# Two attentions in another order on five engines, and another pair of banks for the first shifted scores of the second element

## The chip, the cores and the metric

The kernel runs on the 8 cores of one Trainium2 chip. Each core works on 2 of the 16 images, and the cores don't talk to each other. The metric is the device time of the slowest core in microseconds, the median of 3 runs. Each core has TensorE (PE, matrix products into PSUM), VectorE (DVE), ScalarE (ACT), GpSimd (POOL) and SyncE (SP, which issues DMAs). PSUM has 8 banks of 128 partitions x 512 float32.

## The reference

A convolutional LSTM over the rows of the image, a spatial mixing by two reflected matrices, and then two transformer layers on the 256 positions of an image as tokens (C = 96 channels). The change lies in the two layers:

```python
t = _to_tokens(x)
t = t + _L2_attn_ref(_ln_t(t), L2_attn_Wq, ...)
t = t + _L2_ffn_ref(_ln_t(t), L2_ffn_gate_w, ...)
t = t + _L3_attn_ref(_ln_t(t), L3_attn_wk, ...)
t = t + _L3_ffn_ref(_ln_t(t), L3_ffn_gate_w, ...)

# attention, 6 heads of 16
scores = jnp.where(causal, q @ k / scale, -jnp.inf)
weights = jax.nn.softmax(scores, axis=-1)
ctx = weights @ v
return ctx @ Wo + bo

# experts, 4 of which the 2 with the largest gate count
probs = jax.nn.softmax(x @ gate_w + gate_b, axis=-1)
masked = probs * mask
masked = masked / (jnp.sum(masked, axis=-1, keepdims=True) + 1e-09)
h = jax.nn.gelu(x @ w1 + b1, approximate=False)
out = sum over e of masked[e] * (h @ w2 + b2)
```

## The kernel before

The two images of a core are "element" 0 and 1 (`b` in the code), the layers are `l` = 0 and 1 (called layer 1 and layer 2 here). The kernel names every engine's instructions in a list of its own, in the order in which they run; engines wait for each other by semaphores, and a wait holds up all that stands behind it on that engine. There is no scheduler. Each element owns four PSUM banks (`own_bank(b, 0..3)`), and most of the order follows from which bank is free.

An attention of one element goes through these steps. `transpose_tokens` (TensorE, L687) turns the normalised tokens, `round_tokens` (ScalarE, L433) or `round_here` (VectorE, L1179) rounds them to `xh`, and `split_tokens` (L1184) takes the rest, `xl`. `project_qk` (L699 to L703) makes queries and keys for a pair `j` of heads, `round_qk` (ScalarE, L442, `neg_high`) and `split_qk` (VectorE, L1189) split them. `scores` (L737 to L746) multiplies them and `reduce_scores` (VectorE, L1196, `blk_max`) takes the largest of each block, `make_shift` (L1203) joins them, `transpose_shift` (L755) and `copy_shift` (ScalarE, L453) bring them to the other layout. `shifted_scores` (L776 to L792) multiplies keys and queries once more, transposed, and subtracts the shift, so that `exp` (ScalarE, L457) can be taken; `project_v` (L720) and `copy_v` (L448) make the values. `weighted_values` (L801, three heads each), `copy_pv` (L462, `pv_sb`), `transpose_pv` (L811), `normalise_heads` (VectorE, L1209 and L1213), `transpose_heads` (L817), `copy_heads` (L467, `heads_T`), `project_heads` (L823) and `add_attention` (L1220) end it. `scores(l, b, 1)` writes banks 2 and 3, in which the second and third pair's queries and keys lay, so it waits until all three `split_qk` of that element are done.

Before the experts come `norm_stats`, a power on GpSimd (L336), `norm_apply` (L1173) and `transpose_tokens`, then `start_experts` (L848 to L852, with the gates between), the gates' steps on VectorE (L1241 to L1265, in four parts named `differences`, `shares`, `ranks`, `weights`, with powers on GpSimd, L342, between the first two), Gelu on ScalarE (L474) and `expert_out` (L867) in 12 steps `i` per element, and `add_expert` (L1281). The experts of element 0 run while element 1's attention ends, those of element 1 while element 0's next attention begins. `low_part` (L1031), `round_b2` (L1054) and `split_b2` (L1059) prepare weights on VectorE where there is room. `keep_warm` (L544) is a number of matmuls on zeros that nobody reads.

## Time and profile before

| | |
|---|---|
| median of 3 runs | 144.34 us (144.22 to 144.40) |
| the profiled execution | 144.98 us |
| its span on the slowest core | 143.2 us (all cores: 141.7 to 143.2) |
| busy: TensorE, VectorE, ScalarE, GpSimd | 134.8, 92.4, 80.1, 19.9 us |
| LSTM and mixing | up to about 46 us |
| layer 1: attention, experts | about 46 to 68, 68 to 98 us |
| layer 2: attention, experts | about 92 to 115, 115 to 140 us |

Stretches are in microseconds of the profiled core's span. TensorE is busy for most of it, and a part of that is fillers: 91 matmuls of `keep_warm` have 29.5 us. So its busy share says little; what counts is where it waits, and what stands ahead of the instruction that somebody waits for. A row of a timeline gives start, duration and how many instructions of a form it merges; a bracket gives idle time ahead of it and who ended it.

### The profile page before, as it was taken

How to read it: one execution, taken by the hardware profiler on the slowest of the kernel's cores; microseconds unless marked ns; L12 is line 12 of the kernel's file. 1: busy time of each engine (PE TensorE's matmuls, PEld its weight loads, DVE VectorE, ACT ScalarE, POOL GpSimd, SP SyncE). 2: the span in 40 equal slices, each digit the busy share in tenths (PEclk: the TensorE clock that was granted, in tenths of full speed). 3: DMA queues.
4: the chain of work that ended last, by engine and by line, in shares of the span. 5: the costliest groups of instructions: out<-in, count | busy, mean ns of one | idle time of the engine just before them, and what ended most of it. 6: DMA issues, size and time to landing. Idle time of an engine off the chain costs nothing.

```text
span 143.2 us, 3641 instructions; the slowest of 8 cores (141.7 to 143.2 us)
## 1 busy us (share of the span) xinstructions
PE 134.8 (94%) x1417; PEld 111.5 (78%) x1417; DVE 92.4 (65%) x364; ACT 80.1 (56%) x224; POOL 19.9 (14%) x40
## 2 busy tenths in 40 slices
PE   6899999999898999999989999999999998999992
PEld 5577767776565888677789899989677768999991
DVE  3157767758798697594368967798277444843811
ACT  4034647777692748458454455783762765455442
POOL 7812000000013000001311050000100113014000
PEclk9999999999999999999999999999999999999999
DMA  3999991000000000000000000000000000000001
GB/s 82 182 293 310 305 368 52 7 0 5 0 0 0 2 5 0 0 5 0 0 0 5 0 0 2 5 0 2 0 5 0 0 5 0 0 0 5 0 0 55
DMA packets 1632, 6.08 MB, mean 42 GB/s; under 512 B 224, under 2 KB 656, under 8 KB 1360
## 3 DMA queue, kind: packets, MB, share of 16 engines
q1 hardware_dynamic: 1344, 5.58, 12.7%
q10 hardware_dynamic: 272, 0.28, 0.7%
q8 instruction: 11, 0.18, 0.6%
q14 instruction: 5, 0.04, 0.1%
HBM read 5.66 MB, written 0.20 MB: 41 GB/s over the span
## 4 chain that ended last, share of the span: by engine, by line
PE 71%; DVE 15%; ACT 5%; DMA 4%; issue 2%; POOL 1%; DVEq 0%
PE psum L867 14%; PE psum L544 9%; PE psum L848 5%; PE psum L579 5%; PE psum L801 4%; PE psum L852 4%; PE psum L849 4%; DMA image<-in_x 4%; DVE blk_max L1196 3%; PE psum L699 2%; ACT neg_high L442 2%; PE psum L776 2%; PE psum L561 2%; PE psum L737 2%; PE psum L700 1%
## 5 line engine op out<-in xcount | busy, mean ns | idle before, releaser
L544 PE MATMUL psum<-idle 128*128 128x512 f32 (+1 forms) x91 | 29.5, 442 | 1.2 <-DVE idle L991 1.2
L474 ACT ACTIVATE act_h<-psum,ffn_w 128x256 f32<-128x256 f32 x48 | 20.9, 471 | 16.9 <-PE psum L852 16.6
L867 PE MATMUL psum<-ffn_w,act_h 128*128 128x96 f32 x192 | 26.6, 272 | 0.0
L867 PEld LDWEIGHTS psum<-ffn_w,act_h 128*128 128x128 f32 x192 | 24.3, 191 | 0.1
L544 PEld LDWEIGHTS psum<-idle 128*128 128x128 f32 x91 | 16.9, 205 | 5.8 <-issue 1.8
L848 PE MATMUL psum<-xh,w_high 128*128 128x256 f32 x48 | 15.8, 329 | 0.3
L852 PE MATMUL psum<-xl,w_high 128*128 128x256 f32 x48 | 13.8, 287 | 0.2 <-DVE xl L1184 0.2
L336 POOL TENSOR_TENSOR ln_rstd<-ln_var,half_neg 128x2 f32<-128x2 f32 x8 | 5.6, 699 | 59.5 <-DVE ln_var L1168 59.2
L849 PE MATMUL psum<-xh,w_low 128*128 128x256 f32 x48 | 13.4, 280 | 0.0
L579 PEld LDWEIGHTS psum<-hid,lstm_w 112*48 112x48 f32 x240 | 9.4, 124 | 4.8 <-DVE hid L1118 4.4
L1196 DVE TENSOR_REDUCE blk_max<-psum 128x6 f32<-128x768 f32 x12 | 11.3, 952 | 2.7 <-PE psum L746 2.7
L442 ACT ACTIVATE neg_high<-psum,const 112x256 fp32r<-112x256 f32 x24 | 9.5, 477 | 4.3 <-PE psum L703 4.2
L457 ACT ACTIVATE probs_T<-psum 128x384 f32<-128x384 f32 x24 | 9.9, 497 | 3.3 <-PE psum L792 3.3
L579 PE MATMUL psum<-hid,lstm_w 112*48 112x32 f32 x240 | 11.2, 211 | 0.7 <-issue 0.3
L1281 DVE SCALAR_TENSOR_TENSOR tok<-psum,gate,tok 128x96 f32<-128x96 f32 x28 | 7.6, 313 | 5.1 <-PE psum L867 4.7
L1189 DVE TENSOR_TENSOR qk_split<-psum,neg_high 112x512 fp32r<-112x512 f32 x12 | 8.1, 689 | 4.0 <-ACT neg_high L442 3.8
L848 PEld LDWEIGHTS psum<-xh,w_high 128*128 128x128 f32 x48 | 9.1, 190 | 1.6 <-issue 1.5
L852 PEld LDWEIGHTS psum<-xl,w_high 128*128 128x128 f32 x48 | 9.0, 188 | 0.6 <-DVE xl L1184 0.4
L849 PEld LDWEIGHTS psum<-xh,w_low 128*128 128x128 f32 x48 | 9.1, 190 | 0.0
L342 POOL TENSOR_TENSOR g_exp<-euler,g_diff 128x8 f32<-128x8 f32 x4 | 6.5, 1636 | 18.4 <-DVE g_diff L1244 18.4
L384 ACT ACTIVATE zero_gf<-psum 112x32 f32<-112x32 f32 x16 | 3.2, 200 | 9.6 <-PE psum L579 5.9
L579 PE MATMUL psum<-hid,ws_mid 112*48 112x32 f32 x120 | 7.9, 209 | 0.0
(182 smaller groups left out, 282.5 us busy)
## 6 DMA issues: line engine op xcount, KB each, us to landing
ffn_w<-in_ffn SPq DMA_DIRECT2D x2, 1544.0 KB, 16.8
att_w<-in_att SPq DMA_DIRECT2D x2, 432.0 KB, 12.3
const<-in_const SPq DMA_DIRECT2D x1, 761.5 KB, 8.1
lstm_w<-in_lstm SPq DMA_DIRECT2D x1, 252.4 KB, 6.0
lstm_w<-in_lstm SPq DMA_DIRECT2D x1, 252.0 KB, 4.4
image<-in_x ACTq DMA_DIRECT2D x1, 192.0 KB, 5.4
out<-out_sb SPq DMA_DIRECT2D x1, 96.0 KB, 1.7
ws_mid<-in_lstm SPq DMA_DIRECT2D x1, 48.0 KB, 5.8
```

The lines of the kernel that those rows point to most:

```text
L442: last = nc.scalar.activation(neg_high[:, b, j, a, :], own_bank(b, QK[j])[0:GM, a * T:(a + 1) * T], ACT.Copy, scale=neg)
L457: nc.scalar.activation(probs_T[:, b, h, :], shifted_bank(b, h // 2, h % 2)[:, 0:3 * HALF], ACT.Exp, scale=QK_SCALE[l]).then_inc(exp_done[b ...
L474: nc.scalar.activation(act_h[:, b, i % 4, :], hidden_out(b, i), ACT.Gelu, bias=part(ffn_w[l], FFN_AT, "b1")[:, i:i + 1]).then_inc(gelu_don ...
L544: mm(bank[at][:, 0:n], idle[:, 0:HALF], idle[:, 0:n], start=True, stop=True)
L579: last = mm(gate_out(r, q)[:, :, 0, :], taps[tap][:, q, :], hid[:, r, :, tap:tap + W], start=False, stop=tap == 2, skip_group_check=True)
L848: mm(out, w1_high[l][:, w], xh[:, cols], start=True, stop=False)
L849: mm(out, w1_low[l][:, w], xh[:, cols], start=False, stop=False)
L852: mm(out, w1_high[l][:, w], xl[:, cols], start=False, stop=True).then_inc(h_mm[b], 1)
L867: last = mm(out[:, t, :], act_h[:, b, i % 4, t * HALF:(t + 1) * HALF], part(ffn_w[l], FFN_AT, "w2")[:, i * C:(i + 1) * C], start=False, st ...
L1189: tt(qk_split[:, b, j, :, :].rearrange("p a t -> p (a t)"), own_bank(b, QK[j])[0:GM, :], neg_high[:, b, j, :, :].rearrange("p a t -> p (a ...
L1196: nc.vector.tensor_reduce(blk_max[:, b, 2 * j:2 * j + 2, :], pair, AX.X, ALU.max).then_inc(s_max[b], 1)
L1281: last = stt((last_tok if final else tok)[:, at, :], out[:, t, :], gate_scalar[:, at, e, :], tok[:, at, :], ALU.mult, ALU.add)
```

## The change

It moves work on TensorE, ScalarE and VectorE in both attentions, and changes one bank. By part:

- `shifted_bank`: the first shifted pair of element 1 (`j` = 0) goes to element 0's banks 0 and 1; so far the third pair went to element 0's banks 1 and 2. `shifted_scores` is cut into `shifted_products` and `subtract_shift`. The products of element 1's first pair wait for element 0's six exponentials in place of element 1's three reductions; the third pair no longer waits for `pv_copied[0]`.
- Layer 1, TensorE: element 1's second and third scores each go ahead of a group of element 0's weighted values; element 1's `project_v` goes ahead of `transpose_pv(0)`; the first shifted products go ahead of `transpose_heads(0)`. Both groups of element 1's weighted values and `transpose_pv(0, 1)` go ahead of `transpose_tokens(1, 0)`, out of the experts; two of four fillers there go. ScalarE's `copy_pv(0, 1)` goes ahead of the table load for Gelu.
- Layer 1, VectorE: `round_b2(0)` and `low_part(0, 1, 2)` stand between reductions, `split_b2(0)` behind `norm_stats`, `round_b2(1)` behind `norm_apply(1, 1)`.
- Between the layers: the second and third scores of element 0 come earlier among the last experts, `project_v(1, 0)` behind them; the third shifted pair and a group of weighted values of element 0 stand around `transpose_tokens(2, 1)`, and two fillers go. Element 1's tokens are rounded by VectorE in place of ScalarE.
- Layer 2: on all three engines, element 0's steps stand ahead of element 1's where both are open.

```diff
@@ -266,7 +266,7 @@
 def shifted_bank(b, j, a):
-    return own_bank(0, HIDDEN[a]) if b and j == NJ - 1 else own_bank(b, SCORES[j][a])
+    return own_bank(0 if j == 0 else b, SCORES[j][a])
@@ -491,19 +491,22 @@
         else:
-            for j in range(NJ):
-                round_qk(l, 1, j)
+            round_qk(l, 1, 0)
+            round_qk(l, 1, 1)
             copy_pv(l, 0)
+            round_qk(l, 1, 2)
+            copy_heads(l, 0)
             copy_v(l, 1)
-            copy_heads(l, 0)
             copy_shift(l, 1)
...
             exp(l, 1, h)
+        if l == 0:
+            copy_pv(l, 1)
         load_table(2 * l + 2, ACT.Gelu)
...
             gelu(l, 0, i)
-            if i == 0:
+            if i == 0 and l:
                 copy_pv(l, 1)
@@ -519,12 +522,10 @@
             load_table(2 * l + 3, ACT.Exp)
+            copy_shift(l + 1, 0)
             copy_v(l + 1, 0)
-            copy_shift(l + 1, 0)
             for h in range(NH):
                 exp(l + 1, 0, h)
-                if h == 3:
-                    round_tokens(2 * l + 2, 1)
     act.wait_ge(outT_mm, 1)
@@ -756,15 +757,19 @@
     def shifted_scores(l, b, j):
-
-        pe.wait_ge(s_max[b], NJ * (l + 1))
+        shifted_products(l, b, j)
+        subtract_shift(l, b, j)
+
+    def shifted_products(l, b, j):
+
+        if j == 0 and b:
+            pe.wait_ge(exp_done[0], NH * (l + 1))
+        else:
+            pe.wait_ge(s_max[b], NJ * (l + 1))
         if j == 1:
...
             pe.wait_ge(exp_done[b], NH * l + 2)
-        if j == 2 and b:
-            pe.wait_ge(exp_done[0], NH * (l + 1))
-            pe.wait_ge(pv_copied[0], l + 1)
@@ -785,8 +790,11 @@
                    skip_group_check=True)
+
+    def subtract_shift(l, b, j):
         if j == 0:
             pe.wait_ge(shiftT_copied[b], l + 1)
+        out = [shifted_bank(b, j, a) for a in range(2)]
         for a in range(2):
@@ -897,37 +905,41 @@
             shifted_scores(l, 0, 2)
+            scores(l, 1, 1)
             weighted_values(l, 0, 0)
-            scores(l, 1, 1)
+            scores(l, 1, 2)
             weighted_values(l, 0, 1)
-            scores(l, 1, 2)
+            project_v(l, 1)
             transpose_pv(l, 0)
-            project_v(l, 1)
             transpose_shift(l, 1)
+            shifted_products(l, 1, 0)
             transpose_heads(l, 0)
-            shifted_scores(l, 1, 0)
+            subtract_shift(l, 1, 0)
             project_heads(l, 0)
...
         else:
-            for j in range(NJ):
-                project_qk(l, 1, j)
-            weighted_values(l, 0, 0)
+            project_qk(l, 1, 0)
+            project_qk(l, 1, 1)
+            weighted_values(l, 0, 1)
+            project_qk(l, 1, 2)
             scores(l, 1, 0)
-            weighted_values(l, 0, 1)
+            transpose_pv(l, 0)
             scores(l, 1, 1)
-            transpose_pv(l, 0)
+            transpose_heads(l, 0)
             scores(l, 1, 2)
+            project_heads(l, 0)
             project_v(l, 1)
-            transpose_heads(l, 0)
-            keep_warm(HIDDEN[0], 1)
+            shifted_products(l, 1, 0)
             transpose_shift(l, 1)
-            project_heads(l, 0)
-            shifted_scores(l, 1, 0)
+            subtract_shift(l, 1, 0)
             shifted_scores(l, 1, 1)
...
         weighted_values(l, 1, 0)
-        keep_warm(TOK, (4, 1)[l])
+        if l == 0:
+            weighted_values(l, 1, 1)
+            transpose_pv(l, 1)
+        keep_warm(TOK, (2, 1)[l])
         transpose_tokens(2 * l + 1, 0)
@@ -935,9 +947,10 @@
         start_experts(l, 0)
-        weighted_values(l, 1, 1)
+        if l:
+            weighted_values(l, 1, 1)
         for i in range(NI):
-            if i == 1:
+            if i == 1 and l:
                 transpose_pv(l, 1)
@@ -959,21 +972,22 @@
                     project_qk(l + 1, 0, i - 5)
-                if i in (8, 9, 10):
-                    scores(l + 1, 0, i - 8)
-                if i == 11:
-                    project_v(l + 1, 0)
+                if i == 8:
+                    scores(l + 1, 0, 0)
             if i % 2 == 0 and i + 2 < NI:
...
                 expert_hidden(l, 1, i + 3)
+            if i in (8, 9) and l + 1 < LAYERS:
+                scores(l + 1, 0, i - 7)
             expert_out(l, 1, i)
...
             transpose_shift(l + 1, 0)
+            project_v(l + 1, 0)
             shifted_scores(l + 1, 0, 0)
             shifted_scores(l + 1, 0, 1)
-            keep_warm(NBANKS + HIDDEN[1], 2)
+            shifted_scores(l + 1, 0, 2)
             transpose_tokens(2 * l + 2, 1)
-            shifted_scores(l + 1, 0, 2)
+            weighted_values(l + 1, 0, 0)
     pe.wait_ge(y_added[0], NE * LAYERS)
@@ -1055,7 +1069,7 @@
-        dve.wait_ge(b2_rounded, LAYERS)
+        dve.wait_ge(b2_rounded, l + 1)
         stt(b2_split[0:2, l, :, :].rearrange("p e d -> p (e d)"), b2_high[:, l, :].bitcast(F32),
@@ -1310,26 +1324,29 @@
             low_part(0, 1, 3)
+            round_b2(0)
             reduce_scores(l, 1, 0)
             reduce_scores(l, 1, 1)
+            low_part(0, 1, 2)
             reduce_scores(l, 1, 2)
...
             normalise_heads(l, 0)
-            low_part(0, 1, 2)
-            round_b2(0)
-            round_b2(1)
-            split_b2(0)
         else:
+            round_here(first, 1)
             split_tokens(first, 1)
-            for j in range(NJ):
-                split_qk(l, 1, j)
+            low_part(1, 1, 3)
+            split_qk(l, 1, 0)
+            split_qk(l, 1, 1)
             reduce_scores(l, 1, 0)
+            split_qk(l, 1, 2)
+            normalise_heads(l, 0)
             reduce_scores(l, 1, 1)
-            normalise_heads(l, 0)
             reduce_scores(l, 1, 2)
...
         norm_stats(first + 1, 0)
+        if l == 0:
+            split_b2(0)
         norm_apply(first + 1, 0)
@@ -1344,6 +1361,7 @@
         if l == 0:
+            round_b2(1)
             split_b2(1)
@@ -1372,12 +1390,10 @@
             reduce_scores(l + 1, 0, 0)
-        add_expert(l, 1, 2)
-        if l + 1 < LAYERS:
             reduce_scores(l + 1, 0, 1)
-            low_part(1, 1, 3)
             reduce_scores(l + 1, 0, 2)
             make_shift(l + 1, 0)
+        add_expert(l, 1, 2)
         add_expert(l, 1, 3)
...
```

On TensorE in layer 1, from the second and third shifted pair's end to the experts, this stood before (L801 weighted values, L544 fillers, L687 tokens, L848 the first expert; `exp_done1` is element 1's exponentials):

```order
L801 MATMUL psum<-probs_T,vals 32x256 [waits exp_done1]
L801 MATMUL psum<-probs_T,vals 32x256 x2
L801 MATMUL psum<-probs_T,vals 32x128 x3
L544 MATMUL psum<-idle 128x512 x4
L687 MATMUL psum<-const,ln_x 96x128 [waits ln_done0]
L687 MATMUL psum<-const,ln_x 96x128
L544 MATMUL psum<-idle 128x512 x2
L848 MATMUL psum<-xh,w1_high0 128x256 [waits b2_done,xh_done0,w_split,exp_done1]
```

and on TensorE at the same place this stands now (L809 weighted values, L819 `transpose_pv`, L545 and L688 as L544 and L687; the first expert follows):

```order
L809 MATMUL psum<-probs_T,vals 32x256 [waits exp_done1]
L809 MATMUL psum<-probs_T,vals 32x256 x2
L809 MATMUL psum<-probs_T,vals 32x128 x3
L809 MATMUL psum<-probs_T,vals 32x256 [waits exp_done1]
L809 MATMUL psum<-probs_T,vals 32x256 x2
L809 MATMUL psum<-probs_T,vals 32x128 x3
L819 MATMUL psum<-const,pv_sb 128x96 [waits exp_done1,pv_copied1]
L819 MATMUL psum<-const,pv_sb 128x96 x3
L545 MATMUL psum<-idle 128x512 x2
L688 MATMUL psum<-const,ln_x 96x128 [waits ln_done0]
L688 MATMUL psum<-const,ln_x 96x128
L545 MATMUL psum<-idle 128x512 x2
```

The second group of weighted values and the transposition of the values moved ahead of the tokens; two fillers are gone.

On TensorE in layer 2, from element 1's second scores to its shift, this stood before (L737 to L746 scores, L720 to L722 `project_v`, L817 heads, L755 shift, L823 `project_heads`):

```order
L737 MATMUL psum<-qk_split 128x128 [waits s_max1]
L737 MATMUL psum<-qk_split 128x128
L740 MATMUL psum<-qk_split 128x256 x2
L746 MATMUL psum<-mask_s,mask_t 128x2x64 x4
L720 MATMUL psum<-qkv_high1,xh 128x96 [waits s_max1]
...
L817 MATMUL psum<-const,heads 96x128 [waits heads_done0]
L817 MATMUL psum<-const,heads 96x128
L544 MATMUL psum<-idle 128x512
L755 MATMUL psum<-const,shift 128x128 [waits shift_done1]
L755 MATMUL psum<-const,shift 128x128 x2
L823 MATMUL psum<-att_w1,heads_T 128x96 [waits headsT_copied0]
```

and on TensorE at the same place this stands now (L825 heads, L738 scores, L831 `project_heads`, L721 `project_v`, L781 to L790 shifted products, L756 shift):

```order
L825 MATMUL psum<-const,heads 96x128 [waits heads_done0]
L825 MATMUL psum<-const,heads 96x128
L738 MATMUL psum<-qk_split 128x128 [waits s_max1]
...
L831 MATMUL psum<-att_w1,heads_T 128x96 [waits headsT_copied0]
L831 MATMUL psum<-att_w1,heads_T 128x96
L721 MATMUL psum<-qkv_high1,xh 128x96 [waits s_max1]
...
L781 MATMUL psum<-qk_split 128x256 [waits exp_done0]
L781 MATMUL psum<-qk_split 128x256
L783 MATMUL psum<-qk_split 128x128 x2
L790 MATMUL psum<-mask_t,mask_a 128x2x64 x4
L756 MATMUL psum<-const,shift 128x128 [waits shift_done1]
L756 MATMUL psum<-const,shift 128x128 x2
```

`transpose_heads` and `project_heads` moved ahead, and the first shifted products now stand ahead of the shift's transposition, with `project_heads` and `project_v`.

On VectorE in layer 2, element 1's splits (`qk_split`) and reductions (`blk_max`) and element 0's heads stood like this:

```order
L1184 TENSOR_TENSOR xl<-psum,xh 96x256 [waits xh_done1]
L1189 TENSOR_TENSOR qk_split<-psum,neg_high 112x512 [waits qk_rounded1] x3
L1196 TENSOR_REDUCE blk_max<-psum 128x6 [waits s_mm1] x2
L1209 RECIPROCAL den<-psum 128x12 [waits pvT_mm0]
L1213 TENSOR_TENSOR heads<-psum,den 128x2x48 [waits den_done0]
L1213 TENSOR_TENSOR heads<-psum,den 128x2x48
L1196 TENSOR_REDUCE blk_max<-psum 128x6 [waits s_mm1]
L1203 COPY shift<-blk_max 128x2x3 [waits s_max1]
```

and on VectorE at the same place they stand like this now (L1198 is `split_tokens`, L1045 to L1049 `low_part`, L1203 `split_qk`, L1210 `reduce_scores`):

```order
L1198 TENSOR_TENSOR xl<-psum,xh 96x256 [waits xh_done1]
L1045 TENSOR_TENSOR w1_low1<-ffn_w1,w1_high1 128x516 [waits w_rounded]
L1048 CAST gw_split1<-w1_high1 128x4
L1049 TENSOR_TENSOR gw_split1<-ffn_w1,w1_high1 128x4
L1203 TENSOR_TENSOR qk_split<-psum,neg_high 112x512 [waits qk_rounded1] x2
L1210 TENSOR_REDUCE blk_max<-psum 128x6 [waits s_mm1]
L1203 TENSOR_TENSOR qk_split<-psum,neg_high 112x512 [waits qk_rounded1]
L1223 RECIPROCAL den<-psum 128x12 [waits pvT_mm0]
L1227 TENSOR_TENSOR heads<-psum,den 128x2x48 [waits den_done0]
L1227 TENSOR_TENSOR heads<-psum,den 128x2x48
L1210 TENSOR_REDUCE blk_max<-psum 128x6 [waits s_mm1] x2
```

The first reduction moved ahead of the third split, the heads ahead of the second reduction, and `low_part` came in ahead of the splits.

## Rows read from the trace of the kernel before

**Rows 1.** The page: its first line, and the granted clock in 40 slices.

```profile
span 143.2 us, 3641 instructions; the slowest of 8 cores (141.7 to 143.2 us)
...
PEclk9999999999999999999999999999999999999999
```

**Rows 2.** Timeline of TensorE, layer 1: start us, us, engine, line, operation, count, [idle before].

```profile
59.03 0.85 PE L801 MATMUL psum<-probs_T,vals 128*32 128x256 f32 x12
...
60.58 0.55 PE L811 MATMUL psum<-const,pv_sb 96*128 96x96 f32 x4
60.91 0.29 PE L720 MATMUL psum<-qkv_high,xh 128*128 128x96 f32 x1
...
63.58 0.69 PE L823 MATMUL psum<-att_w,heads_T 97*128 97x96 f32 x4
...
66.45 1.20 PE L544 MATMUL psum<-idle 128*128 128x512 f32 x4
67.49 0.38 PE L687 MATMUL psum<-const,ln_x 128*96 128x128 f32 x2
...
73.43 0.42 PE L817 MATMUL psum<-const,heads 128*96 128x128 f32 x2 [0.40 <-DVE heads L1213]
```

**Rows 3.** Timeline of ScalarE, layer 1.

```profile
59.94 0.59 ACT L462 ACTIVATE pv_sb<-psum 96x512 f32<-96x512 f32 x1 [1.35 <-PE psum L801]
...
62.87 0.38 ACT L467 ACTIVATE heads_T<-psum 96x256 f32<-96x256 f32 x1
...
65.13 1.64 ACT L457 ACTIVATE probs_T<-psum 128x384 f32<-128x384 f32 x4 [0.56 <-PE psum L792]
```

**Rows 4.** Timeline of VectorE, layer 1.

```profile
61.67 0.23 DVE L1209 RECIPROCAL den<-psum 128x12 f32<-128x12 f32 x1
...
62.87 0.61 DVE L1054 CAST b_high<-ffn_w 2x384 fp32r<-2x384 f32 x2
...
73.29 0.15 DVE L1248 TENSOR_REDUCE g_sum<-g_exp 128x2 f32<-128x8 f32 x1
```

**Rows 5.** Timeline of GpSimd, layer 1: the gates' powers for element 0.

```profile
70.45 1.64 POOL L342 TENSOR_TENSOR g_exp<-euler,g_diff 128x8 f32<-128x8 f32 x1 [4.07 <-DVE g_diff L1244]
```

**Rows 6.** The chain that ended last, from 80 us: start us, us, what.

```profile
80.04 0.43 PE psum L867 x4
...
80.56 0.54 DVE tok L1281 x2
...
82.16 0.38 PE psum L852
```

**Rows 7.** Timeline of TensorE, layer 2's attention.

```profile
101.42 0.42 PE L687 MATMUL psum<-const,ln_x 128*96 128x128 f32 x2 [0.27 <-DVE ln_x L1173]
...
102.60 0.37 PE L699 MATMUL psum<-xh,qkv_high 128*112 128x256 f32 x1
...
105.67 0.33 PE L737 MATMUL psum<-qk_split 48*128 48x128 f32 x2
...
106.27 0.85 PE L801 MATMUL psum<-probs_T,vals 128*32 128x256 f32 x12
107.05 0.33 PE L737 MATMUL psum<-qk_split 48*128 48x128 f32 x2
...
110.52 0.55 PE L755 MATMUL psum<-const,shift 128*128 128x128 f32 x3 [0.25 <-DVE shift L1204]
...
114.77 0.38 PE L687 MATMUL psum<-const,ln_x 128*96 128x128 f32 x2
```

**Rows 8.** Timeline of ScalarE, layer 2's attention, element 1.

```profile
111.10 0.49 ACT L453 ACTIVATE shift_T<-psum 128x384 fp32r<-128x384 f32 x1 [0.66 <-PE psum L755]
...
112.34 2.41 ACT L457 ACTIVATE probs_T<-psum 128x384 f32<-128x384 f32 x6 [0.75 <-PE psum L792]
```

**Rows 9.** Timeline of VectorE, layer 2's attention, element 1.

```profile
104.54 2.15 DVE L1189 TENSOR_TENSOR qk_split<-psum,neg_high 112x512 fp32r<-112x512 f32 x3 [1.82 <-ACT neg_high L442]
...
107.77 0.96 DVE L1196 TENSOR_REDUCE blk_max<-psum 128x6 f32<-128x768 f32 x1 [0.21 <-PE psum L746]
```

## The prediction

> **What bounds the kernel now.** I read the page first, then the timelines of TensorE, ScalarE, VectorE and GpSimd over the two attentions, then the chain of waits where the second element enters layer 1's experts. The span is 143.2 us and the granted clock is full in all 40 slices [rows 1], so a late matmul here is late because of what it waits for or what stands ahead of it, and each engine runs its list in the order in which it is written. Three things matter.
>
> First, in layer 1 element 0's tokens are transposed at 67.49, straight behind one group of element 1's weighted values and four fillers [rows 2]. From there a long chain runs through the gates: GpSimd's powers start at 70.45 and take 1.64 [rows 5], VectorE goes on with the shares at 73.29 [rows 4].
>
> Second, VectorE is then the engine that decides at 82.16: TensorE's matmul on element 1's low tokens waits for `xl`, and the chain of waits enters VectorE only at 80.56, from an expert product of 80.04 [rows 6]. Both engines are late there by almost the same amount.
>
> Third, in layer 2 element 1's chain decides: reductions at 107.77 and after, transposed shift at 110.52, exponentials at 112.34, and at 114.77 the transposition of element 0's tokens behind element 1's weighted values [rows 7 to 9].
>
> **Layer 1, element 0's values.** Ahead of `copy_pv(0)` TensorE used to have values, scores, values; it now has scores, values, scores, values. A block of scores costs 0.60 (105.67 to 106.27), a block of values 0.78 (106.27 to 107.05) [rows 7]. One block of scores more is at most +0.60; the first block of scores follows other work of the same shape and wins about 0.1 back, so +0.5: `pv_sb` at 60.4 instead of 59.94 [rows 3]. The transposition of the values moves from 60.58 to about 61.1 and ends 0.55 later, at 61.65 [rows 2]. VectorE used to take it only at 61.67, because it was still reducing [rows 4]. So the delay eats a slack of 0.5 and element 0's heads come when they came.
>
> **Layer 1, element 1's exponentials.** The first shifted pair is now multiplied ahead of `transpose_heads`, so only its subtraction is left behind the shift's copy. The later pairs stand behind `project_heads`, which ran at 63.58 behind that pair [rows 2], though `heads_T` was copied at 62.87 + 0.38 = 63.25 [rows 3]. At 63.30 it is 0.28 earlier. The last four exponentials ran from 65.13 to 66.77 [rows 3], now to 66.5 (bounds: 66.25 if the whole first pair's lead is kept, 66.8 if none is).
>
> **Layer 1, the tokens.** New ahead of `transpose_tokens(1, 0)` stand `weighted_values(0, 1, 1)` and `transpose_pv(0, 1)`; two of four fillers go. The values start when the last exponential is done, 66.55. The copy follows 0.91 later (59.03 to 59.94), takes 0.59, and TensorE follows after 0.05 (60.53 to 60.58) [rows 2, 3]: 66.55 + 0.91 + 0.59 + 0.05 = 68.1. The four transposes cost 0.33 (60.58 to 60.91), two fillers at 0.26 (four from 66.45 to 67.49) another 0.5 [rows 2]: the tokens are transposed at **68.9, 1.4 later than 67.49** (bounds 1.1 and 1.7). The table load of Gelu, now behind the copy, ends before the first Gelu can start and costs nothing.
>
> The powers are ready at 70.45 + 1.64 + 1.4 = 73.5 [rows 5]. The shares, until now at 73.29 because VectorE first normalised element 1's heads, then start at 73.5: only **+0.2**. VectorE runs from there to `xl` without a pause worth naming. `round_b2(1)` is now in that run; two such casts took 0.61 [rows 4], so one is **+0.3**. That makes 0.5, of which about 0.1 to 0.2 is given back, because VectorE had to wait for TensorE at 80.56 [rows 6] and TensorE is no later now: **`xl` comes 0.4 late (bounds 0.1 and 0.7)**.
>
> TensorE itself loses 1.4 at the tokens and is rid of 0.78 + 0.33 in the expert stretch, and of the wait of 0.40 ahead of the heads at 73.43 [rows 2]. It is between 0.3 late and 0.5 early at 82, in either case ahead of `xl`. So the work moved out of the experts becomes a longer wait at the place of 82.16. From there to layer 2 TensorE has no listed wait, so nothing catches up the 0.4.
>
> **Between the layers.** `project_v(1, 0)` moves behind the last expert product, so that element 1's last expert is added about 0.6 earlier; but its tokens are now transposed behind the third shifted pair, which waits for the second exponential. I take the transposition at 101.4 as before (bounds 0.3 either way). Rounding on VectorE instead of ScalarE and taking `low_part(1, 1, 3)` into VectorE's pause of 1.82 [rows 9] I cost at nothing: VectorE has no other work there. If that pause were filled the cast would cost 0.4. `split_b2(0)` runs while GpSimd computes a power; nothing waits for it before the experts.
>
> **Layer 2, element 1's scores.** From the transposes to the first projection it was 1.18 with a shifted pair in it [rows 7]; now there are 0.3 and a block of values of 0.78. The other block of values moves from behind the projections to between them. The first scores of element 1 stay at 105.7 (105.67 before). The change is on VectorE: three splits ran as one stretch from 104.54 to 106.69 [rows 9], and now the first reduction stands ahead of the third split. It can start 0.72 after the scores (107.05 to 107.77 [rows 7, 9]), at 106.4, and takes 0.96; the third split, 0.7, ends at 108.05. The second scores write the banks that this split reads, so TensorE has them at **108.1 instead of 107.05**. VectorE normalises element 0's heads in that gap, so it then reduces twice in a row: 108.1 + 0.72 + 2 x 0.96 = 110.75, with two small operations 110.95. The shift was transposed at 110.52 behind a wait of 0.25 on VectorE [rows 7]. Now it can be at 111.0; but `project_heads`, `project_v` and the first shifted products stand ahead of it, which I put at 111.45 (bounds 111.0 and 111.7).
>
> The shift's copy starts 0.58 after its transposition and takes 0.49 [rows 7, 8]; the subtraction follows in 0.05, the first exponential 0.45 after that: 111.45 + 1.57 = **113.0 instead of 112.34, +0.7** (bounds +0.2 and +1.0). The new banks would let the first shifted products run before the last reduction; here TensorE reaches them when all reductions are done, so they gain nothing and stand ahead of the transposition. Exponentials to token transposes took 2.43 (112.34 to 114.77) in an order that stays [rows 7, 8], so element 0's tokens are at 115.5. Element 0's projection, some 0.5 earlier, gains nothing: its tokens are still transposed behind element 1's values. Behind that the programs are the same to the end.
>
> **The sum.** 0.4 + 0.7 = +1.1 on a span of 143.2 [rows 1]. The profiled execution took 144.98, 1.78 outside the span and 0.64 above the median of 144.34; on the median the forecast is 144.34 + 1.1 = **145.45**. The terms' bounds give 144.34 + 0.1 + 0.2 = 144.65 and 144.34 + 0.7 + 1.0 = 146.05.
>
> **Rivals.**
> 1. *TensorE's own time decides: faster.* Five fillers go (two in layer 1, two between the layers, one in layer 2), 0.26 each, 1.3 in all [rows 2]. If they delay what stands behind them, the time is 144.34 - 1.3 = 143.0. For it: the four fillers at 66.45 do hold back the tokens. Against it: where the others stood, TensorE still waited behind them, 0.27 at 101.42 and 0.25 at 110.52 [rows 7]. It decides if the new waits at 82 and 107 come to less than 1.3; I count 0.9 and 1.05 at least. Chance 0.10.
> 2. *VectorE keeps up in layer 1: no change.* If `xl` is there by 82.1 after all, TensorE's lead of up to 0.5 counts: 144.34 - 0.5 + 0.7 = 144.55. For it: VectorE and TensorE are nearly tied at 80.56 [rows 6]. Against: +0.2 and +0.3 both stand on the run that ends there. Chance 0.12.
> 3. *The clock falls.* The new waits, about 1.2 at 82 and 1.0 at 107, are longer than any listed wait of TensorE in these stretches (0.40 at 73.43 [rows 2]). The trace has only the upper level of 2.4 GHz, so the price has no row: between nothing and one slice of 143.2 / 40 = 3.6 run at 1.2 GHz, which costs another 3.6, 149.0 in all. Chance 0.04. The Trainium skill ("TensorE: Matmul & The Clock Gate", section "Why this matters for your kernels") says that idle gaps between bursts of matmuls bring the half clock back if they are long enough; no run here shows it.
>
> **How the numbers follow.** The forecast has 0.74, the rivals 0.10, 0.12 and 0.04. Within 0.2% is 144.05 to 144.63, about what a measurement of this kernel can tell from no change: rival 2 lies in it, with a little of the forecast's lower tail, 0.13. Faster is rival 1 and a remnant, 0.11. Slower is the rest, 0.76. The range leaves out rivals 1 and 3 and the tails, and reaches to rival 2: 144.4 to 146.2.
>
> **What would show it.** Right: element 0's tokens transposed near 68.9 and shares near 73.5; a wait of over 1 us on `xl` before element 1's first expert matmul, 0.4 later; in layer 2 a wait near 1 us of TensorE ahead of element 1's second scores, on the third split; the first exponential of element 1 about 0.7 later, counted from its projections. Wrong: `xl` no later than 82.2 of the old scale (rival 2), no wait on the third split, or a granted clock below full in any slice.

## The result and the profile after

The changed kernel takes 150.06 and 150.87 us; the kernel before, run beside it, 144.37 (median of 4). The ratio is 1.041, 95% interval 1.035 to 1.048: some 6 us slower, where 1.1 was forecast and 146.2 was the upper end. Runs more than 1.5% above the fastest of their kernel, or with one die (four of the eight cores) over 1% longer than the other at a lower clock, stand in no time and no count here unless it says all runs; of the changed kernel these are 153.21 and 172.53. The profiled execution is the one of 150.87. Its page, by the lines of [rows 1]:

```profile
span 149.0 us, 3629 instructions; the slowest of 8 cores (146.9 to 149.0 us)
...
PEclk9999999999999999999999999999955559999999
```

The granted clock stands at 5 tenths, the level of 1.2 GHz, in four slices from about 108 to 122 us; nothing like it is in [rows 1]. Every core has such a stretch:

```profile
core 0: 147.5 us, clock 0.962
...
core 3: 147.9 us, clock 0.963
core 4: 148.4 us, clock 0.953
...
core 7: 149.0 us, clock 0.954
```

A core's clock of the trace starts with its first instruction, and the first 50 us vary by some 1.5 us from core to core. To compare kernels I count from a **mark**: the start of the transposition of element 0's shift in layer 1. In the kernel before, core 7, it is this row of TensorE's timeline:

```profile
54.21 0.53 PE L755 MATMUL psum<-const,shift 128*128 128x128 f32 x3
```

Counted from it, the same point of the same program lies within 0.1 us on the cores at full clock. (Line numbers are those of each kernel.) So 67.49 and 101.42 and 114.77 of [rows 2, 7] are 13.28, 47.21 and 60.56. TensorE of the changed kernel, core 7, layer 1 (start, duration, engine, line, operation, and in brackets the wait):

```profile
53.67 0.53 PE L756 MATMUL psum<-const,shift 128*128 128x128 f32 x3
...
65.97 0.85 PE L809 MATMUL psum<-probs_T,vals 128*32 128x256 f32 x12 [0.30 <-ACT probs_T L457]
67.53 0.55 PE L819 MATMUL psum<-const,pv_sb 96*128 96x96 f32 x4 [0.70 <-ACT pv_sb L462]
67.86 0.71 PE L545 MATMUL psum<-idle 128*128 128x512 f32 x2
68.41 0.38 PE L688 MATMUL psum<-const,ln_x 128*96 128x128 f32 x2
...
82.10 0.39 PE L860 MATMUL psum<-xl,w_high 128*128 128x256 f32 x1 [1.09 <-DVE xl L1198]
```

Element 0's tokens are at 14.74, 1.46 later than before; element 1's low tokens are met at 28.43 after a wait of 1.09, where [rows 6] give 82.16 - 54.21 = 27.95: 0.48 later. In layer 2, the same core:

```profile
101.35 0.42 PE L688 MATMUL psum<-const,ln_x 128*96 128x128 f32 x2
...
105.75 0.33 PE L738 MATMUL psum<-qk_split 48*128 48x128 f32 x2
...
106.35 0.55 PE L819 MATMUL psum<-const,pv_sb 96*128 96x96 f32 x4
108.08 0.33 PE L738 MATMUL psum<-qk_split 48*128 48x128 f32 x2 [1.17 <-DVE qk_split L1203]
...
108.71 0.66 PE L825 MATMUL psum<-const,heads 128*96 128x128 f32 x2
109.30 0.47 PE L738 MATMUL psum<-qk_split 48*128 48x128 f32 x2
...
110.35 1.17 PE L831 MATMUL psum<-att_w,heads_T 97*128 97x96 f32 x4
...
120.16 0.63 PE L688 MATMUL psum<-const,ln_x 128*96 128x128 f32 x2
```

The wait of 1.17 ahead of element 1's second scores stands in the place and in about the length that was forecast. Right behind it the durations grow: a block of scores lasts 0.63 (108.08 to 108.71) and the next 1.05 (109.30 to 110.35), the transposed tokens 0.63 where [rows 7] have 0.38. The stretches of the same core (us, TensorE's busy time and instructions, granted clock, DMA share, GB/s):

```profile
102.00:105.00 3.00, 3.00 (x37) 1.00 0.02 5
105.00:108.00 3.00, 1.90 (x18) 1.00 0.00 0
108.00:111.00 3.00, 2.92 (x21) 0.60 0.00 0
111.00:114.00 3.00, 3.00 (x19) 0.50 0.00 0
...
120.00:123.00 3.00, 3.00 (x15) 0.63 0.00 0
123.00:130.00 7.00, 6.60 (x64) 1.00 0.01 2
```

Element 0's tokens come at 120.16 - 53.67 = 66.49 from the mark, 5.93 later than before.

### The profile page after: what moved, and what is told of

It reads as the page before. It is cut to its first block, busy times and chain, and to the rows that moved or that the text cites. A ratio compares the mean times of both kernels' runs of the same rounds, so it can differ in the third digit from the quotient of the medians.

```text
span 149.0 us, 3629 instructions; the slowest of 8 cores (146.9 to 149.0 us)
## 1 busy us (share of the span) xinstructions
PE 138.0 (93%) x1412; PEld 114.5 (77%) x1412; DVE 92.6 (62%) x365; ACT 80.2 (54%) x223; POOL 20.2 (14%) x40
## 4 chain that ended last, share of the span: by engine, by line
PE 69%; DVE 15%; ACT 6%; DMA 4%; issue 3%; POOL 2%; DVEq 0%
PE psum L875 11%; PE psum L545 9%; PE psum L580 5%; PE psum L809 4%; PE psum L856 4%; DMA lstm_w<-in_lstm 4%; PE psum L860 3%; PE psum L857 3%; PE psum L800 2%; PE psum L781 2%; PE psum L790 2%; PE psum L700 2%; ACT probs_T L457 2%; PE psum L738 2%; ACT neg_high L442 2%
## 5 line engine op out<-in xcount | busy, mean ns | idle before, releaser
L545 PE MATMUL psum<-idle 128*128 128x512 f32 (+1 forms) x86 | 28.6, 452 | 1.2 <-DVE idle L1005 1.2
L875 PE MATMUL psum<-ffn_w,act_h 128*128 128x96 f32 x192 | 26.1, 272 | 0.0
L545 PEld LDWEIGHTS psum<-idle 128*128 128x128 f32 x86 | 16.4, 211 | 5.5 <-issue 1.6
L1210 DVE TENSOR_REDUCE blk_max<-psum 128x6 f32<-128x768 f32 x12 | 11.4, 955 | 2.6 <-PE psum L747 2.5
L1203 DVE TENSOR_TENSOR qk_split<-psum,neg_high 112x512 fp32r<-112x512 f32 x12 | 8.1, 689 | 3.1 <-ACT neg_high L442 3.0
```

What stands on the lines that cost most here:

```text
L545: mm(bank[at][:, 0:n], idle[:, 0:HALF], idle[:, 0:n], start=True, stop=True)
L875: last = mm(out[:, t, :], act_h[:, b, i % 4, t * HALF:(t + 1) * HALF], part(ffn_w[l], FFN_AT, "w2")[:, i * C:(i + 1) * C], start=False, st ...
L1203: tt(qk_split[:, b, j, :, :].rearrange("p a t -> p (a t)"), own_bank(b, QK[j])[0:GM, :], neg_high[:, b, j, :, :].rearrange("p a t -> p (a ...
L1210: nc.vector.tensor_reduce(blk_max[:, b, 2 * j:2 * j + 2, :], pair, AX.X, ALU.max).then_inc(s_max[b], 1)
```

## The experiments

All times are beside the kernel before, which had 144.3 to 144.5 in every batch. "Fallen" is a core whose mean granted clock is below 0.99; the kernel before has 0 of 344 such cores. The rows from four fillers to the third split ran on one chip, the last row on another, and those between them on a third; the kernel before keeps its clock on all three.

| kernel | us | ratio, 95% | fallen cores |
|---|---|---|---|
| changed kernel | 150.06, 150.87 | 1.041 (1.035 to 1.048) | 16 of 16 |
| four fillers in the wait | 147.95 | 1.027 (1.017 to 1.037) | 10 of 24 |
| layer 1's part alone | 145.27 | 1.006 (1.002 to 1.010) | 2 of 72 |
| layer 2's part alone | 151.03 | 1.045 (1.038 to 1.052) | 31 of 32 |
| third split first again | 151.48 | 1.047 (1.035 to 1.060) | 16 of 16 |
| seven fillers in two waits | 146.69 | 1.016 (1.013 to 1.019) | 6 of 32 |
| before, without five fillers | 145.24 (1 run) | none | 3 of 8 |
| part between the layers alone | 143.79 | 0.995 (0.993 to 0.997) | 0 of 56 |
| layer 1's part, cast moved back | 144.5 (1 run) | none | 0 of 8 |
| between the layers, two fillers fewer | 143.39 | 0.993 (0.992 to 0.994) | 0 of 48 |
| before, one line of VectorE moved | 148.72 | none | 3 of 16 |
| the same, three fillers in its wait | 145.24 | 1.007 (1.005 to 1.008) | 0 of 40 |

And from the mark, on cores at full clock (core 0; before and the changed kernel core 7): element 0's tokens in layer 1 (A), element 1's low tokens in layer 1 (B), element 1's tokens for layer 2 (C), element 0's tokens behind layer 2's attention (D), each at the start of TensorE's instruction.

| kernel | A | B | C | D |
|---|---|---|---|---|
| before | 13.28 | 27.95 | 47.21 | 60.56 |
| changed (clock falls ahead of D) | 14.74 | 28.43 | 47.68 | 66.49 |
| four fillers in the wait | 14.74 | 28.43 | 47.67 | 61.85 |
| layer 1's part alone | 14.75 | 28.45 | 47.73 | 61.09 |
| layer 2's part alone | 13.28 | 27.94 | 47.20 | 61.37 |
| between the layers alone | 13.27 | 27.95 | 46.63 | 59.99 |
| layer 1's part, cast moved back | 14.74 | 28.05 | 47.34 | 60.70 |
| between the layers, two fillers fewer | 12.83 | 27.56 | 46.20 | 59.55 |
| one line of VectorE moved | 13.27 | 27.94 | 47.23 | 61.53 |

The theory at the start: the new order costs about 1.1 us, and the rest is the clock, which falls behind the wait of 1.17. The rivals: it falls for another reason (layer 1's wait, the fillers taken out), or the order itself costs all of it.

**Four fillers in the wait.**

```diff
                     transpose_pv(l, 0)
+                    keep_warm(HIDDEN[0], 4)
                     scores(l, 1, 1)
```

> The changed kernel with four fillers (512 columns each, 0.26 us each) on TensorE straight ahead of element 1's second scores in layer 2, where TensorE waits 1.17 us; nothing else. Theory (the new order costs 1.1 us by itself, and the wait of 1.17 us lets the granted clock fall to 1.2 GHz): granted clock 1.00 from 105 to 125, about 145.5 us (145.0 to 146.0). Rival A (the clock falls for another reason, the thin work of the whole attention or the earlier wait of 1.09 us on the low tokens in layer 1): the clock still falls, about 150.5.

It lies between the two: 10 of 24 cores fall instead of all, and the other cores show what the order costs: 61.85 - 60.56 = 1.29 at D. But the clock still falls on some. Core 1, its stretches and some of its rows:

```profile
107.00:110.00 3.00, 2.88 (x30) 1.00 0.00 0
110.00:113.00 3.00, 2.42 (x18) 0.54 0.00 0
```

```profile
107.12 0.33 PE L738 MATMUL psum<-qk_split 48*128 48x128 f32 x2 [0.21 <-DVE qk_split L1204]
...
110.22 0.61 PE L790 MATMUL psum<-mask_t,mask_a 64*128 64x128 f32 x4
...
112.24 0.69 PE L800 MATMUL psum<-shift_T,neg_sel 64*128 64x384 f32 x2 [0.58 <-ACT shift_T L453]
```

and core 5:

```profile
110.74 0.39 PE L790 MATMUL psum<-mask_t,mask_a 64*128 64x128 f32 x4
...
112.18 0.44 PE L800 MATMUL psum<-shift_T,neg_sel 64*128 64x384 f32 x2 [0.58 <-ACT shift_T L453]
...
112.74 0.64 PE L790 MATMUL psum<-mask_t,mask_a 64*128 64x128 f32 x4
```

So the one wait is not all. TensorE waits a second time, 0.58 for the shift's copy: in the kernel before `project_heads` and the first shifted products stood in that place, and the change has moved them ahead of the shift's transposition. On core 5 the matmuls on the masks take 0.39 ahead of that wait and 0.64 behind it, so the clock falls there. On core 1 they take 0.61 already ahead of it: there the clock is down with only 0.21 left of the first wait, and no run shows what brought it down.

**Each part alone.** Both kernels carry the new banks; the first has layer 1's edits, the second those between the layers and in layer 2.

```diff
...
+                if l == 0:
+                    weighted_values(l, 1, 1)
+                    transpose_pv(l, 1)
-                keep_warm(TOK, (4, 1)[l])
+                keep_warm(TOK, (2, 1)[l])
...
```

> Only layer 1's part of the change (with the new banks); between the layers and in layer 2 everything stands as before. Theory: the wait of about 1.1 us on element 1's low tokens near 82 is there, the granted clock stays at 1.00 in all slices, and the time is before plus 0.4 to 0.5: 144.8. Rival A (that wait or the two missing fillers of layer 1 cause the fall): the clock falls in layer 2 here too, 149 or more. Rival B (layer 1's part costs nothing by itself): 144.3.

As the theory had it in the trace: B is 0.50 late and D 0.53. In time it is 0.9 (0.3 to 1.4), more than forecast, with 0.5 inside the interval. The wait on the low tokens is there, and it is nearly harmless to the clock: 2 of 72 cores.

```diff
...
-                    for j in range(NJ):
-                        project_qk(l, 1, j)
-                    weighted_values(l, 0, 0)
+                    project_qk(l, 1, 0)
+                    project_qk(l, 1, 1)
+                    weighted_values(l, 0, 1)
+                    project_qk(l, 1, 2)
                     scores(l, 1, 0)
-                    weighted_values(l, 0, 1)
+                    transpose_pv(l, 0)
                     scores(l, 1, 1)
...
```

> Only the part of the change between the layers and in layer 2 (with the new banks); layer 1 stands as before. Theory: the wait of about 1.2 us ahead of element 1's second scores is there, the granted clock falls to 0.50 behind it for about 13 us, about 150.0 us. Rival A (layer 1's part is needed for the fall): clock 1.00 throughout, 145.1.

31 of 32 cores fall: layer 2's part is enough. The one core that does not (core 0 of the profiled run) shows what this order costs by itself:

```profile
52.80 0.53 PE L754 MATMUL psum<-const,shift 128*128 128x128 f32 x3
...
106.72 0.33 PE L736 MATMUL psum<-qk_split 48*128 48x128 f32 x2 [1.17 <-DVE qk_split L1196]
...
114.17 0.38 PE L686 MATMUL psum<-const,ln_x 128*96 128x128 f32 x2
```

114.17 - 52.80 = 61.37, that is 0.81 later than before. And 0.53 of layer 1's part with 0.81 of this one makes 1.34, the 1.29 of the kernel with fillers: the terms add up.

**The third split first again.**

```diff
                     split_qk(l, 1, 1)
+                    split_qk(l, 1, 2)
                     reduce_scores(l, 1, 0)
-                    split_qk(l, 1, 2)
                     normalise_heads(l, 0)
```

> The changed kernel with one line of VectorE's list moved in layer 2: element 1's third split ahead of its first reduction, as before the change. Theory: TensorE's wait ahead of the second scores shrinks from 1.17 to 0.4 or less, the second scores come about 0.8 earlier, the granted clock stays at 1.00, and the time is 144.9 (layer 1's 0.5 stays, layer 2's 0.7 goes almost whole). Rival A (the thin work around it is enough, whatever the wait): the clock falls as before, about 149.8.

A miss: every core falls. The lists of TensorE and VectorE show why the one wait did not go but became two (core 7):

```profile
106.82 0.33 PE L738 MATMUL psum<-qk_split 48*128 48x128 f32 x2 [0.64 <-DVE qk_split L1203]
...
108.28 0.66 PE L825 MATMUL psum<-const,heads 128*96 128x128 f32 x2 [0.79 <-DVE heads L1227]
```

```profile
106.07 0.69 DVE L1203 TENSOR_TENSOR qk_split<-psum,neg_high 112x512 fp32r<-112x512 f32 x1 [0.95 <-ACT neg_high L442]
```

The third split itself waits 0.95 for ScalarE's rounding of the third pair, whose projection the change has moved behind a block of values, and element 0's heads now come behind a longer stretch of VectorE. No single wait of this stretch is over 0.8, and yet the clock falls. The theory had to be widened from the longest wait to the whole stretch from 105 to 113 with all its waits.

**Seven fillers in two waits**: five in the first, two ahead of the subtraction that waits for the shift's copy.

```diff
+                    keep_warm(HIDDEN[0], 5)
                     scores(l, 1, 1)
...
                     transpose_shift(l, 1)
+                    keep_warm(HIDDEN[1], 2)
                     subtract_shift(l, 1, 0)
```

> The changed kernel with five fillers ahead of element 1's second scores in layer 2 and two more between the transposition of element 1's shift and its subtraction, where TensorE waits 0.58 us for the shift's copy. Theory (the granted clock falls behind a stretch in which TensorE works thinly and waits, and each filled wait counts): fewer cores fall than with four fillers in one place, 0 to 2 of 8 per run, undisturbed runs at 145.6 us, and cores at full clock have element 1's layer 2 tokens 1.3 us later than before, counted from the first transposed shift. Rival (the fall has nothing to do with how much TensorE did there): as many cores fall as in the changed kernel, 150.5.

In the profiled run no core falls in layer 2 any more (on another chip than the kernel with four fillers), D stays at 61.84 (core 0), and the time comes down to 146.69, above the 145.6 expected. What is left in that run is smaller and lies elsewhere: core 6 falls in layer 1, behind its wait for the low tokens, which this kernel leaves open, and loses 1.6 us there.

```profile
81.21 0.38 PE L860 MATMUL psum<-xl,w_high 128*128 128x256 f32 x1 [1.10 <-DVE xl L1200]
```

```profile
79.00:81.00 2.00, 1.11 (x10) 1.00 0.00 0
81.00:83.00 2.00, 1.79 (x14) 0.94 0.00 0
83.00:85.00 2.00, 2.00 (x12) 0.50 0.00 0
```

**The kernel before without the five fillers that the change takes out.**

```diff
-                    keep_warm(HIDDEN[0], 1)
...
-                keep_warm(TOK, (4, 1)[l])
+                keep_warm(TOK, (2, 1)[l])
...
-                    keep_warm(NBANKS + HIDDEN[1], 2)
```

> The kernel before without the five fillers that the change removes (two of four ahead of layer 1's tokens, two between the layers, one in layer 2's attention); every other instruction as before. Theory: the fillers stood where TensorE would have waited anyway but for the two in layer 1, the granted clock stays at 1.00 because the blocks of values still stand between the scores, 144.0 to 144.3 us. Rival 1 of the prediction (the fillers hold back what stands behind them): 143.0. Rival A (the missing fillers alone let the clock fall): 148 or more.

Cores at full clock are 0.41 earlier at D (60.15), not 1.3, and the clock does fall on some cores, as the last rival had it. All four runs, 145.24 to 150.24, have three to five fallen cores; in that of the table three stand at 0.988. The rows are from the run of 149.37, in which four fell, two in each of two places where a filler stood. Core 1, between the layers, first where it waits:

```profile
99.85 0.42 PE L687 MATMUL psum<-const,ln_x 128*96 128x128 f32 x2 [0.94 <-DVE ln_x L1171]
...
101.03 0.52 PE L699 MATMUL psum<-xh,qkv_high 128*112 128x256 f32 x1
```

```profile
98.00:101.00 3.00, 2.06 (x24) 1.00 0.01 3
101.00:104.00 3.00, 3.00 (x16) 0.52 0.00 0
```

and core 3 ahead of the shift's transposition in layer 2, which lasts 0.90 here and 0.55 in [rows 7]:

```profile
109.12 0.90 PE L755 MATMUL psum<-const,shift 128*128 128x128 f32 x3 [0.49 <-DVE shift L1202]
```

So these fillers were not idle ballast: with them the two waits are 0.27 and 0.25 [rows 7].

**One line of VectorE alone, and the same with its wait filled.** This pair bears most on the cause. In the kernel before only the first reduction goes ahead of the third split; blocks of values, scores and filler stay.

```diff
-                    for j in range(NJ):
-                        split_qk(l, 1, j)
+                    split_qk(l, 1, 0)
+                    split_qk(l, 1, 1)
                     reduce_scores(l, 1, 0)
+                    split_qk(l, 1, 2)
                     reduce_scores(l, 1, 1)
```

> The kernel before with one line of VectorE's list moved: in layer 2 element 1's first reduction stands ahead of its third split, as in the change; the blocks of values, the scores and the filler stay where they were. Theory 1 (this line is the cost of layer 2's order): element 1's second scores wait for the third split behind a block of values, about 1.0 us, and element 0's layer 2 tokens are transposed 0.8 to 1.0 us later, at 61.4 to 61.6 counted from the first transposed shift (60.56 before). Theory 2 on the clock (what counts is how much TensorE does in the whole stretch): at most half of the cores fall below 0.99, 145.2 to 147 us in runs where one falls. Rival (one wait of about 1 us is enough by itself): as many fall as in layer 2's part, nearly all, 150 us.

TensorE waits 0.87 us, and D is at 61.53 on cores at full clock: 0.97 later, so this line is more than the whole cost of layer 2's order (0.81), and the rest of that part gives 0.16 back. In all five runs one to three cores fall (11 of 40), fewer than half, and since the slowest core is the time, every run takes 148.61 to 148.75. I had put a run with one fallen core at 147 at most. Core 0, at full clock, by its mark of 52.73, and the stretches of core 2, which falls:

```profile
106.55 0.33 PE L737 MATMUL psum<-qk_split 48*128 48x128 f32 x2 [0.87 <-DVE qk_split L1189]
...
114.26 0.38 PE L687 MATMUL psum<-const,ln_x 128*96 128x128 f32 x2
```

```profile
107.00:110.00 3.00, 2.66 (x27) 0.95 0.00 0
110.00:113.00 3.00, 3.00 (x16) 0.50 0.00 0
```

Then three fillers in that wait, and nothing else:

```diff
                     weighted_values(l, 0, 1)
+                    keep_warm(HIDDEN[0], 3)
                     scores(l, 1, 1)
```

> The kernel of the run before (before's order, but with element 1's first reduction ahead of its third split in layer 2) with three fillers of 0.26 us in the wait of 0.87 us that this makes on TensorE ahead of element 1's second scores. The second scores come when they came. Theory (the wait itself lets the granted clock fall; the order costs 0.97 us): no core below 0.99, element 0's layer 2 tokens at 61.5 counted from the first transposed shift, 145.35 us (145.2 to 145.6). Rival (the clock falls for the late chain behind it, whatever fills the wait): 148.7 as without the fillers.

```profile
106.21 0.97 PE L544 MATMUL psum<-idle 128*128 128x512 f32 x3
107.16 0.33 PE L737 MATMUL psum<-qk_split 48*128 48x128 f32 x2
...
114.88 0.38 PE L687 MATMUL psum<-const,ln_x 128*96 128x128 f32 x2
```

The scores come no earlier and D stays (114.88, less the mark at 53.36, is 61.52), so every dependence is as late as without the fillers. No core falls in any of six runs (one of which took 148.45 with every clock full), and the time is 145.24, ratio 1.007: the order's 0.97 us and nothing more. By this pair the other 3.5 us come from TensorE's idleness in the wait and not from the late chain behind it. One gap is left: the two kernels ran on different chips, and no run has both on one.

**Layer 1's term taken apart.** Layer 1's part alone, with the second cast of the output biases back in the attention.

```diff
                     round_b2(0)
+                    round_b2(1)
                     reduce_scores(l, 1, 0)
...
-                    round_b2(1)
                     split_b2(1)
```

> Layer 1's part of the change alone, with one more step undone: the second cast of the output biases on VectorE stands in layer 1's attention again, beside the first. The term at stake is the 0.49 us by which element 1's low tokens and all behind them came late with layer 1's part alone. By the prediction 0.3 of it was this cast and 0.2 the shares: 0.2 late stays (counted from the first transposed shift to element 0's layer 2 tokens: 33.0 us; before 32.8, with layer 1's part 33.3). Rival (the whole delay comes from the later tokens): 33.3 stays.

B goes from 28.45 to 28.05: the cast is worth 0.40, and 0.10 is left for the later tokens.

**A version that beats both.** Layer 1 and layer 2's attention as before; only the part between the layers, with element 1's tokens ahead of the third shifted pair.

```diff
...
                 if l + 1 < LAYERS:
                     transpose_shift(l + 1, 0)
+                    project_v(l + 1, 0)
                     shifted_scores(l + 1, 0, 0)
                     shifted_scores(l + 1, 0, 1)
                     keep_warm(NBANKS + HIDDEN[1], 2)
                     transpose_tokens(2 * l + 2, 1)
                     shifted_scores(l + 1, 0, 2)
...
```

> Layer 1 and layer 2's attention in the order of before; only the part between the layers is taken from the change (element 0's last scores one expert earlier, its value projection behind the last expert product, reductions ahead of element 1's expert 2, rounding on VectorE), with the transposition of element 1's tokens ahead of the third shifted pair, as before the change. Theory: element 1's tokens are ready 0.6 us earlier (its last expert is added earlier by that much) and nothing takes it back: 143.7 us, clock full. Rival (the tokens come earlier but the rounding of projections on ScalarE, behind element 0's exponentials, sets the time): 144.3.

C is 0.58 earlier and nothing takes it back: 143.79, ratio 0.995 (0.993 to 0.997). Then also two of the four fillers ahead of layer 1's tokens go:

```diff
-                keep_warm(TOK, (4, 1)[l])
+                keep_warm(TOK, (2, 1)[l])
```

> The kernel with the part between the layers alone, and two of the four fillers ahead of layer 1's tokens taken out; the fillers between the layers and in layer 2's attention stay. Theory (fillers that stand ahead of ready work cost their own length; where none fall into the two later places, the granted clock stays full): all of layer 2 another 0.41 us earlier, as the cores at full clock showed without any of the five fillers, 143.4 us, clock 1.00. Rival (layer 1's fillers hold the clock up too): some cores at a clock below 0.99, 145 or more.

143.39, ratio 0.993 (0.992 to 0.994), no core fallen. TensorE's rows for A and C, with fillers still ahead of C (mark at 52.74):

```profile
65.57 0.43 PE L685 MATMUL psum<-const,ln_x 128*96 128x128 f32 x2
```

```profile
98.19 0.73 PE L542 MATMUL psum<-idle 128*128 128x512 f32 x2
98.94 0.42 PE L685 MATMUL psum<-const,ln_x 128*96 128x128 f32 x2
```

## Why the prediction was right in its order and wrong in its time

Step by step, in the scale of the kernel before (core 7, mark at 54.21):

- **Layer 1, the tokens**: forecast 68.9; 54.21 + 14.74 = 68.95. Element 1's second values were put at 66.55 and start at 66.51. The chain through the copy was right.
- **Layer 1, the low tokens**: forecast 0.4 late (0.1 to 0.7) with a wait of over 1 us; 0.48 and 1.09. Of the two causes the cast (0.3) measured 0.40. The shares (0.2) start 0.28 later, and 0.10 of the delay is left without the cast.
- **Between the layers**: tokens forecast where they were; C moves with B (0.47). The prediction let the third shifted pair eat an earlier finish of about 0.6; with that pair behind the tokens, in the kernel with the part between the layers alone, 0.58 is gained.
- **Layer 2's second scores**: forecast 108.1 by the old scale for layer 2's part; 106.72 - 52.80 + 54.21 = 108.13 in the kernel that has this part alone. The term was +0.7 (0.2 to 1.0) and measured +0.81.
- **The sum**: +1.1 forecast, 1.29 measured on cores at full clock. With the clock held up, 144.34 + 1.29 gives an estimate of 145.6, inside the range.
- **Rival 1** (fillers delay what stands behind them): the mechanism is there in layer 1, worth 0.41 for two fillers; the other three delay nothing. It does not decide.
- **Rival 3** (the clock falls) is what happened. **This is the step that failed**: every wait was costed at its own length, and the clock got a chance of 0.04 and at most one slice of 3.6 us, with 149.0 as its end. Four slices stand at the half clock; D is 66.49 instead of 61.85, 4.64 lost by then, and about 5 of the 6 us of the result are this.

The prediction named the place, the length of the wait and the fall as the sign that would refute it; that no row had a price for the half clock it then took for a reason to hold it unlikely. Two rows could have warned. The fillers of the kernel before stood exactly where TensorE waits, 0.27 and 0.25 us behind them [rows 7], and the change both lengthens a wait and takes these fillers out; the prediction asked only what they delay. Without them the kernel before loses its clock too. The Trainium skill ("TensorE: Matmul & The Clock Gate", section "Why this matters for your kernels") ties the half clock to idle gaps between bursts of matmuls, longer ones than any wait shown here. The pair of 148.72 and 145.24, which differs by three fillers in one gap, agrees that a gap can bring it, and a wait of 0.87 us was enough on 11 of 40 cores; on the length the measurement decides. But gaps alone don't order the cases: with the wait of 1.1 in layer 1 left open and layer 2 as before, 2 of 72 cores lost their clock; with two of 0.64 and 0.79 in layer 2, all 16.

What stays open is why layer 2's stretch is so much more prone than layer 1's, and why the clock fell on one core behind a wait of only 0.21: no run varied what TensorE multiplies on both sides of a wait. The new banks showed no cost: A, B, and D less C are the same with them (the kernel with the part between the layers alone: 13.27, 27.95 and 13.36) as without (13.28, 27.95 and 13.35).

## What to carry to other kernels

Where a reordering adds a wait on TensorE or takes fillers out beside one, price the half clock too, over several slices and on the slowest of all cores, even when no row of the trace shows it yet. Ask of a filler both what it delays and what clock it holds: put fillers into waits where the data come later than they end, and take out those that stand ahead of ready work. And measure an order's cost from a mark inside the program, on cores at full clock, so that it isn't mixed up with the clock's.

## What was not expected of the hardware

- The fall is drawn per core and per execution: with the same program 3 of 16 or 10 of 24 cores fall, other cores each time. With 8 cores and the slowest as the metric, a fall on 11 of 40 cores reached all five runs.
- A fall begins at the end of a wait or well behind it, and it lasts very differently. In the changed kernel core 4 comes out of its wait of 1.17 (at 107.33) at the half clock, and core 5 (107.23) stays at the full one for another 3 us. As to length, core 6 of the kernel with seven fillers has the half clock from about 83 to 86, the changed kernel's core 7 from about 109 to 122 us.
- On cores at full clock the program repeats to 0.1 us from the mark on, for 60 us; the spread of some 1.5 us between cores comes from ahead of it.
